# Softmax denominators one exponential later, and a new PE order where query slices meet

## The chip, the cores and the metric

The kernel runs on all 8 cores of one Trainium2 chip. Each core computes one half of the sequence of one of the 4 batch entries (2048 of 4096 rows of output), and no core talks to another. The metric is the time in device microseconds (us) of the slowest core. Engines are called by their short names: PE does matrix products (PEld is its weight load), ACT the activation functions, DVE the elementwise work, POOL small scalar work and some DMA issues, SP the other DMA issues.

## The reference

One transformer layer, in two steps:

```
x = x + attn(layernorm(x))        # q, k, v = h @ W + b, 8 heads of 128
    scores = q . k / 32           # per head, 4096 x 4096
    probs  = softmax(scores, over the LAST axis)
    ctx    = probs . v
x = x + ffn(layernorm(x))         # token-shift mix of x with the row before
    r = sigmoid(xr @ W_r.T); k = relu(xk @ W_k.T)**2
    out = r * (k @ W_v.T)
```

The layout of the scores is `bnmg`: query n, key m, head g. The last axis is the head, so the softmax runs over the 8 heads of one pair of query and key, not over the keys. The denominator is a sum of 8 exponentials, needed for each query and key, and the product with v then runs over all keys.

## The kernel before, in words

A first stage (to about 330 us) normalises x, projects q, k and v, keeps k (transposed, `kT`) and v (`vN`) on the chip and writes q to memory. The last stage (from about 1026 us) is the feed-forward part. Between them lies attention, which the change touches.

Attention takes the queries of a core in 9 slices of 228 (`NSL`, `W`). For each slice it walks over 32 tiles of 128 keys, so there are 288 steps n (`NIT`). One step has two halves of 4 heads:

- `scores(n, hf)` (L591): 4 matmuls of PE into PSUM.
- `exps(n, hf)` (L605): one exponential of ACT over 912 columns into the ring `eg`. It frees the PSUM that `scores(n+1, hf)` writes next, so PE waits for ACT there.
- Four steps make a batch b. DVE adds the heads: `sum1` (L619, once per two steps), `sum23` (L625, L628), which gives the denominators `den` of the batch.
- ACT forms the reciprocal as exp(-ln(den)): `log_den` (L635, Ln) and `recip` (L639). They belong to the batch before the one whose exponentials are running.
- `scale` (L645, two per batch, each for two steps) is DVE's product of the exponentials with the reciprocals.
- `ctx(m, hf)` (L656): 4 matmuls of PE with v, nine steps behind (`LAG`, m = n - 9). It waits for `scale`, and for the PSUM banks of the contexts.

The contexts of a slice pile up in four PSUM banks over 32 steps. At m % 32 = 31 the slice ends: ACT copies the banks out (`evacuate`, L671, four copies), PE transposes them in two halves (`turn`, L680), DVE copies each half out of PSUM again (`natural`, L687), POOL adds it to x in memory (`store_ctx`, L698). Only when `natural(q)` is done may `ctx` of the next slice write half q. There are 8 such slice ends within attention; the ninth lies in the tail and has an order of its own.

Nothing schedules this at run time: each engine executes its queue in the order in which the loop over n issues it. `ctx_order(m)` says which contexts PE does after the first half of the scores of a step and which after the second. In the steps after a slice end it holds the contexts back while the turns are done and catches up afterwards.

Of the kernel before, what the change touches and what calls it, by code (L numbers as in the profile page):

```python
# [97 lines left out]
def build_nc():  # L98
# [97 lines left out]
    def psap(off, dims):  # L196
        return bass.AP(ps, off, [[4096, 128]] + dims)
# [340 lines left out]
    def ahead_norm():  # L538
        norm_act("H")
        norm_act(0)  # L540
        norm_act(1)


    def attention(safe):
# [9 lines left out]
        def late_v(i):  # L554
            b, tt, dh = 4 + i % 4, i // 2, i % 2

            def pe(e):
                r = None
                for cj in range(8):
                    lhs, rhs, n = operands("V", 7, i, cj)  # L560
                    r = e.matmul(bank(b), lhs, rhs, start=(cj == 0), stop=(cj == 7))  # L561
                return r
            tok = P.op("tensor", [late[b]], pe)
            o = (28 + tt) * D + dh * 512
            late[b] = v_end[0] = P.op("vector", [tok], lambda e: e.tensor_tensor(
                vN[:, o:o + 512], bank(b), bvb[:, dh * 512:dh * 512 + 512], op=OP.add))

        def cast_wf(i):
            wi, r0 = i // 8, (i % 8) * 128
            wf_tok[wi] = P.dma("gpsimd", "d_wf%d" % wi, [s_pe[12 + 10 * i, 1]], lambda e: e.dma_start(  # L570
                wfd[wi].ap()[r0:r0 + 128, :], wf_h[wi].ap()[r0:r0 + 128, :]))
# [13 lines left out]
        def scores(n, hf):  # L585
            sl, k = n // 32, n % 32

            def pe(e):
                r = None
                for g in range(hf * 4, hf * 4 + 4):  # L590
                    r = e.matmul(ps[:, (g // 2) * 512 + (g % 2) * W:(g // 2) * 512 + (g % 2) * W + W],  # L591
                                 kT[:, k * D + g * 128:k * D + g * 128 + 128],
                                 qsl[sl % 2][:, g * W:(g + 1) * W], start=True, stop=True)
                return r
            toks = [q_load[sl], k_all]
            toks += [e_act[n - 1, hf]] if n else [bank_free[2 * hf], bank_free[2 * hf + 1]]
            s_pe[n, hf] = P.op("tensor", toks, pe)

        def exps(n, hf):
            o = (n % 2) * GW + hf * 4 * W  # L600
            dst = eg[(n // 2) % ring][:, o:o + 4 * W]
            free = c_pe.get((n - 2 * ring, 1))
            src = psap(hf * 1024, [[512, 2], [1, 2 * W]])
            tok = vs[0] if safe else s_pe[n, hf]
            e_act[n, hf] = P.op("scalar", [tok, free], lambda e: e.activation(  # L605
                dst, src, AF.Exp, scale=1.0 / 32.0))

        def guard(n):
            both = psap(0, [[512, 4], [W, 2], [1, W]])
            P.op("vector", [s_pe[n, 0], s_pe[n, 1], vs[0]], lambda e: e.tensor_reduce(  # L610
                mtree[:], psap(0, [[1, W], [512, 4], [W, 2]]), axis=AX.XY, op=OP.max), inc="vs")
            tok = ("vs", P.count["vs"])
            vs[0] = P.op("vector", [tok], lambda e: e.tensor_tensor(
                both, both, ap(mtree, 0, [[0, 4], [0, 2], [1, W]]), op=OP.subtract), inc="vs")
# [19 lines left out]
        def log_den(b):  # L634
            ln_tok[b] = P.op("scalar", [den_tok[b]], lambda e: e.activation(  # L635
                den[b % 2][:], den[b % 2][:], AF.Ln))

        def recip(b):
            r_tok[b] = P.op("scalar", [ln_tok[b], u_tok.get(2 * (b - 2) + 1)], lambda e: e.activation(  # L639
                rr[b % 2][:], den[b % 2][:], AF.Exp, scale=-1.0))  # L640
# [7 lines left out]
        def ctx(n, hf):  # L648
            k = n % 32
            src = eg[(n // 2) % ring]  # L650

            def pe(e):
                r = None
                for g in range(hf * 4, hf * 4 + 4):
                    o = 2048 + (g // 2) * 512 + (g % 2) * W
                    r = e.matmul(ps[:, o:o + W], vN[:, k * D + g * 128:k * D + g * 128 + 128],  # L656
                                 src[:, (n % 2) * GW + g * W:(n % 2) * GW + (g + 1) * W],
                                 start=(k == 0 and g % 2 == 0), stop=(k == 31 and g % 2 == 1))
                return r
            toks = [u_tok[n // 2], v_end[0]]  # L660
            if k == 0:
                if n:
                    toks.append(nat[n // 32 - 1, hf])
                else:
                    toks += [late[4 + 2 * hf], late[5 + 2 * hf]]
            c_pe[n, hf] = P.op("tensor", toks, pe)

        def evacuate(sl, hf, q):
            src = psap(2048 + hf * 1024 + q * HW, [[512, 2], [W, 2], [1, HW]])
            evac[sl, hf, q] = P.op("scalar", [c_pe[32 * sl + 31, hf], cx_out.get((sl - 1, q))],  # L670
                                   lambda e: e.activation(cx[q][:, hf * 4 * HW:(hf + 1) * 4 * HW], src, AF.Copy))  # L671

        def turn(sl, q):
            toks = [evac[sl, 0, 1], evac[sl, 1, q]]

            def pe(e):
                r = None
                for g in range(8):
                    o = 2048 + q * 1024 + g * 128
                    r = e.transpose(ps[0:HW, o:o + 128], cx[q][:, g * HW:(g + 1) * HW], identf[:])  # L680
                return r
            turned[sl, q] = P.op("tensor", toks, pe)
# [20 lines left out]
        def ctx_order(m):  # L703

            k = m % 32
            if m < 0:
                return (), ()
            if m < 32 or k > 3:
                return ((m, 0),), ((m, 1),)
            if k == 0:  # L710
                return ("turn", m // 32 - 1, 0), ()
            if k == 1:
                return ("turn", m // 32 - 1, 1), ((m - 1, 0),)
            if k == 2:
                return ((m - 2, 1), (m - 1, 0)), ((m - 1, 1),)
            return ((m - 1, 0), (m - 1, 1)), ((m, 0), (m, 1))

        for n in range(NIT + LAG):
            m = n - LAG
            b = n // 4  # L720
            j = n % 4
            prev = m // 32 - 1
            if n < NIT:
                one, two = ctx_order(m)
                scores(n, 0)
                if one and one[0] == "turn":
                    turn(*one[1:])
                else:
                    for mm, hf in one:
                        ctx(mm, hf)  # L730
                scores(n, 1)
                for mm, hf in two:
                    ctx(mm, hf)
                for i in {0: (0,), 1: (1,), 2: (2,), 3: (3,), 4: (4, 5), 5: (6, 7)}.get(n, ()):
                    late_v(i)
                if n >= 13 and (n - 13) % 10 == 0 and (n - 13) // 10 < 24:
                    cast_wf((n - 13) // 10)
                if safe:
                    guard(n)
                ends = m >= 0 and m % 32 == 31  # L740
                exps(n, 0)
                if ends:
                    for q in range(2):
                        evacuate(m // 32, 0, q)
                if n % 4 == 2 and b >= 1:
                    recip(b - 1)
                exps(n, 1)
                if ends:
                    for q in range(2):
                        evacuate(m // 32, 1, q)  # L750
                if n % 32 == 12:
                    copy_x(n // 32)
                if n % 4 == 1 and b >= 1:
                    log_den(b - 1)
                if n % 32 == 31 and n // 32 + 2 < NSL:
                    load_q(n // 32 + 2)
                ahead_dma(n)
            elif n == NIT + 1:
                ahead_norm()
                log_den(NB - 1)  # L760
                recip(NB - 1)
            if j == 1 and n < NIT:
                sum1(b, 0)
            if n < NIT and m >= 32 and m % 32 < 2:
                natural(prev, m % 32)
                store_ctx(prev, m % 32)
            ahead_stat(n)
            if j == 2 and 1 <= b <= NB:
                scale(b - 1, 0)
            if j == 3 and n < NIT:  # L770
                sum1(b, 1)
                sum23(b)
            if j == 3 and 1 <= b <= NB:
                scale(b - 1, 1)
            if n >= NIT:
                tail.append(m)
# [288 lines left out]
```

How the kernel before makes its waits and increments, by code:

```python
        def emit(e):  # L76
            for s, v in waits:
                e.wait_ge(s, v)
            r = fn(e)
            if sem is not None:
                r.then_inc(sem, 1)
# [8 lines left out]
        def emit(e):  # L90
            for s, v in waits:
                e.wait_ge(s, v)
            fn(e).then_inc(sem, 16)
# [710 lines left out]
        def emit(e):  # L804
            e.wait_ge(P.sems[flag_tok[0]], flag_tok[1])
            reg = e.alloc_register("over_" + eng)
            e.reg_load(reg, flag[0:1, 0:1])
            with e.If_eq(reg, 0):
                for fn in fast_q[eng]:
                    fn(e)
            with e.Else():
                for fn in safe_q[eng]:
                    fn(e)
# [179 lines left out]
    def finish(e):  # L993
        for name, value in done:
            e.wait_ge(P.sems[name], value)
```

## Time and profile before

| what | value |
|---|---|
| time, median of 3 runs | 1220.53 us (1219.24 to 1221.92) |
| the profiled execution | 1220.43 us |
| its span, slowest core (core 0) | 1218.9 us |
| spans of the 8 cores | 1212.9 to 1218.9 us |
| granted PE clock of the cores, mean | 0.974 to 0.978 of full speed |
| busy share of PE, DVE, ACT over the span | 84%, 75%, 72% |
| first and last Ln on ACT | 344.4 and 1016.5 us |

The shares are means over stages with different limits. In attention ACT and DVE are busy nearly all the time and PE is not; before and after it PE is. A row of the timeline gives start, duration, engine, line, operation, operands, how many instructions are merged in it, and in brackets how long the engine stood idle just before and what released it. Successive instructions of one engine overlap at their ends, so the distance of two starts is what an instruction costs in a full queue, not its duration.

### The profile page before, as it was taken

What the parts mean: (1) busy time and instruction counts of PE and PEld (TensorE: products, weight loads), DVE (VectorE), ACT (ScalarE), POOL (GpSimd) and SP (SyncE); (2) the same over time, 40 slices, a digit from 0 to 9 for tenths busy, and PEclk for the clock granted to TensorE, in tenths of its full rate; (3) what the DMA queues carried; (4) which work ended last, traced back from release to release, by engine and by line L of the source; (5) the groups of instructions that cost most, each with busy time, mean ns of one, the idle gap of its engine ahead of it and who ended that gap; (6) DMA issues with size and microseconds to landing.
All of it is one profiled execution on the core that took longest, in us unless ns stands there. A gap on an engine that the chain in (4) does not pass through costs nothing.

```text
span 1218.9 us, 20672 instructions; the slowest of 8 cores (1212.9 to 1218.9 us)
## 1 busy us (share of the span) xinstructions
PE 1020.2 (84%) x7514; PEld 693.3 (57%) x7514; DVE 909.5 (75%) x932; ACT 871.6 (72%) x1135; POOL 72.7 (6%) x144
## 2 busy tenths in 40 slices
PE   3899999989987877787877877877788775899998
PEld 1444444444456666666666666666666654565654
DVE  4614644546479899989999999899999986667755
ACT  3472242233379999999999999999999986666662
POOL 1200000011000000000000000000000010110000
PEclk9899999989999999999999999999999988999999
DMA  9391121233000222202213023220220554232201
GB/s 282 103 309 53 69 87 35 81 110 97 1 9 10 56 45 60 40 10 65 40 55 49 10 56 49 56 40 11 63 41 1 120 167 139 49 121 70 105 35 69
DMA packets 34500, 87.48 MB, mean 72 GB/s; under 512 B 16460, under 2 KB 16588, under 8 KB 33232
## 3 DMA queue, kind: packets, MB, share of 16 engines
q1 hardware_dynamic: 31040, 71.45, 19.0%
q0 software_dynamic: 3360, 14.70, 7.6%
q8 instruction: 62, 1.02, 0.4%
q14 instruction: 38, 0.31, 0.1%
HBM read 70.40 MB, written 36.73 MB: 88 GB/s over the span
## 4 chain that ended last, share of the span: by engine, by line
PE 68%; ACT 12%; issue 9%; DVE 6%; DMA 2%; SPq 1%; POOL 1%; DVEq 0%; ACTq 0%; POOLq 0%
PE ps L591 18%; PE ps L342 17%; PE ps L656 15%; ACT eg L605 6%; PE ps L901 5%; PE ps L915 5%; ACT rr L639 4%; PE ps L881 4%; DVE cx L687 2%; PE ps L680 1%; PE ps L356 1%; PE ps L561 1%; DMA kst<-wq 1%; DMA kst<-wk 1%; PE ps L281 1%
## 5 line engine op out<-in xcount | busy, mean ns | idle before, releaser
L605 ACT ACTIVATE eg<-ps 128x912 bf16<-128x912 f32 x576 | 510.8, 929 | 34.0 <-PE ps L591 33.4
L591 PE MATMUL ps<-qsl,kT 128*128 128x228 bf16 x2304 | 327.6, 266 | 112.4 <-ACT eg L605 111.8
L656 PE MATMUL ps<-eg,vN 128*128 128x228 bf16 x2304 | 322.7, 265 | 19.6 <-DVE cx L687 16.3
L591 PEld LDWEIGHTS ps<-qsl,kT 128*128 128x128 bf16 x2304 | 197.0, 98 | 199.2 <-issue 173.8
L645 DVE TENSOR_TENSOR eg<-eg,rr 128x3648 bf16<-128x3648 bf16 x144 | 295.4, 2052 | 7.0 <-ACT rr L639 7.0
L656 PEld LDWEIGHTS ps<-eg,vN 128*128 128x128 bf16 x2304 | 226.5, 99 | 31.5 <-issue 24.4
L619 DVE TENSOR_TENSOR d<-eg 128x1824 bf16<-128x1824 bf16 x144 | 159.0, 1104 | 34.0 <-ACT eg L605 32.7
L342 PE MATMUL ps<-xnT,wk 128*128 128x512 bf16 x448 | 103.3, 389 | 1.9 <-ACT xnT L285 1.3
L342 PE MATMUL ps<-wv,xnT 128*128 128x512 bf16 x448 | 99.3, 379 | 1.9 <-ACT wv L219 1.9
L316 DVE TENSOR_TENSOR vN<-ps,bvb 128x512 bf16<-128x512 f32 x56 | 37.0, 683 | 75.5 <-PE ps L342 75.5
L298 ACT ACTIVATE kT<-ps,cvecsb 128x512 bf16<-128x512 f32 x64 | 43.3, 687 | 67.4 <-PE ps L342 54.4
L625 DVE TENSOR_TENSOR d<-d 128x1824 bf16<-128x1824 bf16 x72 | 79.8, 1108 | 7.5
L628 DVE TENSOR_TENSOR den<-d 128x912 f32<-128x912 bf16 x72 | 79.8, 1108 | 7.5
L285 ACT ACTIVATE xnT<-ps 128x1024 bf16<-128x1024 bf16 x32 | 32.4, 1020 | 69.0 <-PE ps L281 69.0
L635 ACT ACTIVATE den<-den 128x912 f32<-128x912 f32 x72 | 69.3, 963 | 16.2 <-DVE den L628 16.2
L342 PEld LDWEIGHTS ps<-xnT,wk 128*128 128x128 bf16 x448 | 44.1, 100 | 54.3 <-issue 6.7
L342 PEld LDWEIGHTS ps<-wv,xnT 128*128 128x128 bf16 x448 | 43.5, 98 | 52.8 <-issue 2.3
L639 ACT ACTIVATE rr<-den 128x912 bf16<-128x912 f32 x72 | 69.0, 959 | 0.1
L901 PE MATMUL ps<-wrTs,xr 128*128 128x512 bf16 x256 | 60.5, 387 | 3.1 <-DVE xr L863 3.1
L304 ACT ACTIVATE qst<-ps,cvecsb 128x512 bf16<-128x512 f32 (+1 forms) x40 | 23.5, 602 | 50.3 <-PE ps L342 34.9
L886 ACT ACTIVATE rl<-ps 128x256 bf16<-128x256 f32 x64 | 24.5, 383 | 47.4 <-PE ps L881 47.4
L342 PE MATMUL ps<-xnT,wq 128*128 128x512 bf16 (+1 forms) x320 | 58.4, 336 | 0.0
(73 smaller groups left out, 892.4 us busy)
## 6 DMA issues: line engine op xcount, KB each, us to landing
xt<-x SPq DMA_DIRECT2D x26, 512.0 KB, 3.4
x<-x1d SPq DMA_DIRECT2D x17, 512.0 KB, 6.5
x1d<-x SPq DMA_DIRECT2D x9, 912.0 KB, 8.8
x1d<-cx POOLq DMA_DIRECT2D x18, 456.0 KB, 7.0
out<-x SPq DMA_DIRECT2D x16, 512.0 KB, 3.1
qd<-qst SPq DMA_DIRECT2D x5, 1024.0 KB, 3.9
kst<-wk SPq DMA_DIRECT2D x8, 512.0 KB, 12.6
kst<-wq SPq DMA_DIRECT2D x8, 512.0 KB, 16.6
```

Source lines behind the costliest of these rows:

```text
L342: r = e.matmul(bank(b, n), lhs, rhs, start=(cj == 0), stop=(cj == 7))
L591: r = e.matmul(ps[:, (g // 2) * 512 + (g % 2) * W:(g // 2) * 512 + (g % 2) * W + W], kT[:, k * D + g * 128:k * D + g * 128 + 128], qsl[sl ...
L605: e_act[n, hf] = P.op("scalar", [tok, free], lambda e: e.activation(dst, src, AF.Exp, scale=1.0 / 32.0))
L619: P.op("vector", [e_act[2 * q + 1, 1], den_tok.get(b - 1)], lambda e: e.tensor_tensor(d1[:, h * 8 * W:(h + 1) * 8 * W], ap(src, 0, [[GW, 2 ...
L625: t2 = P.op("vector", [t1], lambda e: e.tensor_tensor(ap(d1, 0, [[4 * W, 4], [1, 2 * W]]), ap(d1, 0, [[4 * W, 4], [1, 2 * W]]), ap(d1, 2 * ...
L628: den_tok[b] = P.op("vector", [t2, r_tok.get(b - 2)], lambda e: e.tensor_tensor(den[b % 2][:], ap(d1, 0, [[4 * W, 4], [1, W]]), ap(d1, W, ...
L635: ln_tok[b] = P.op("scalar", [den_tok[b]], lambda e: e.activation(den[b % 2][:], den[b % 2][:], AF.Ln))
L639: r_tok[b] = P.op("scalar", [ln_tok[b], u_tok.get(2 * (b - 2) + 1)], lambda e: e.activation(rr[b % 2][:], den[b % 2][:], AF.Exp, scale=-1.0))
L645: u_tok[q] = P.op("vector", [r_tok[b]], lambda e: e.tensor_tensor(dst, dst, ap(rr[b % 2], h * 2 * W, [[W, 2], [0, 8], [1, W]]), op=OP.mult))
L656: r = e.matmul(ps[:, o:o + W], vN[:, k * D + g * 128:k * D + g * 128 + 128], src[:, (n % 2) * GW + g * W:(n % 2) * GW + (g + 1) * W], star ...
L901: r = e.matmul(bank(b), xr[cp][:, cj * 256 + tt * 128:cj * 256 + tt * 128 + 128], wrT[:, cj * D + dh * 512:cj * D + dh * 512 + 512], start ...
L915: r = e.matmul(bank(b), kact[cp][:, dj * 256 + tt * 128:dj * 256 + tt * 128 + 128], wvT[:, dj * D + dh * 512:dj * D + dh * 512 + 512], sta ...
```

## The change

Two things, both of order alone. No instruction is added or taken away, and none changes its size.

1. `log_den(b - 1)` was issued behind both exponentials of the batch's second step; now it stands between the two exponentials of the third step. `recip(b - 1)` stood between those; now it follows them.
2. After a slice end, PE does both score halves of a step ahead of a turn (the turn stood between them). The first contexts of the new slice come one step later (at k = 2, 3, 4, one tile each, in place of k = 1, 2, 3), and the rest is caught up at k = 5, the step in which Ln and the reciprocal stand.

```diff
         def ctx_order(m):
             k = m % 32
-            if m < 0:
+            if m < 0 or (m >= 32 and k < 2):
                 return (), ()
-            if m < 32 or k > 3:
+            if m < 32 or k > 5:
                 return ((m, 0),), ((m, 1),)
-            if k == 0:
-                return ("turn", m // 32 - 1, 0), ()
-            if k == 1:
-                return ("turn", m // 32 - 1, 1), ((m - 1, 0),)
             if k == 2:
-                return ((m - 2, 1), (m - 1, 0)), ((m - 1, 1),)
-            return ((m - 1, 0), (m - 1, 1)), ((m, 0), (m, 1))
+                return (), ((m - 2, 0), (m - 2, 1))
+            if k == 3:
+                return ((m - 2, 0),), ((m - 2, 1),)
+            if k == 4:
+                return ((m - 2, 0),), ((m - 2, 1),)
+            return ((m - 2, 0), (m - 2, 1), (m - 1, 0)), ((m - 1, 1), (m, 0), (m, 1))
...
                 scores(n, 0)
-                if one and one[0] == "turn":
-                    turn(*one[1:])
-                else:
-                    for mm, hf in one:
-                        ctx(mm, hf)
+                for mm, hf in one:
+                    ctx(mm, hf)
                 scores(n, 1)
+                if m >= 32 and m % 32 < 2:
+                    turn(prev, m % 32)
...
                 if n % 4 == 2 and b >= 1:
+                    log_den(b - 1)
+                exps(n, 1)
+                if n % 4 == 2 and b >= 1:
                     recip(b - 1)
-                exps(n, 1)
...
-                if n % 4 == 1 and b >= 1:
-                    log_den(b - 1)
```

ACT's queue over one batch, at the start of attention (L605 is an exponential, L635 the Ln on `den`, L639 the reciprocal into `rr`, `eg_102` the ring buffer of the batch's third and fourth step). Before:

```order
L605 ACTIVATE eg_101<-ps 128x912 x4
L635 ACTIVATE den_96<-den_96 128x912
L605 ACTIVATE eg_102<-ps 128x912
L639 ACTIVATE rr_94<-den_96 128x912
L605 ACTIVATE eg_102<-ps 128x912 x3
L605 ACTIVATE eg_103<-ps 128x912 x4
```

and now:

```order
L605 ACTIVATE eg_101<-ps 128x912 x4
L605 ACTIVATE eg_102<-ps 128x912
L635 ACTIVATE den_96<-den_96 128x912
L605 ACTIVATE eg_102<-ps 128x912
L639 ACTIVATE rr_94<-den_96 128x912
L605 ACTIVATE eg_102<-ps 128x912 x2
```

Both moved back by one exponential; the pattern of neighbours stays exponential, Ln, exponential, reciprocal, exponential.

PE's queue in the steps after a slice end (L591 scores, 4 matmuls a half; L680 a turn; L656 contexts; `eg_103` and `eg_104` hold the first four tiles of the new slice). Before:

```order
L591 MATMUL ps<-qsl_93,kT 128x228 x4
L680 MATMUL ps<-identfsb,cx_105 114x128 x8
L591 MATMUL ps<-qsl_93,kT 128x228 x8
L680 MATMUL ps<-identfsb,cx_106 114x128 x8
L591 MATMUL ps<-qsl_93,kT 128x228 x4
L656 MATMUL ps<-eg_103,vN 128x228 x4
L591 MATMUL ps<-qsl_93,kT 128x228 x4
L656 MATMUL ps<-eg_103,vN 128x228 x8
L591 MATMUL ps<-qsl_93,kT 128x228 x4
L656 MATMUL ps<-eg_103,vN 128x228 x4
L591 MATMUL ps<-qsl_93,kT 128x228 x4
L656 MATMUL ps<-eg_104,vN 128x228 x8
```

and now, from the same place:

```order
L591 MATMUL ps<-qsl_93,kT 128x228 x8
L680 MATMUL ps<-identfsb,cx_105 114x128 x8
L591 MATMUL ps<-qsl_93,kT 128x228 x8
L680 MATMUL ps<-identfsb,cx_106 114x128 x8
L591 MATMUL ps<-qsl_93,kT 128x228 x8
L656 MATMUL ps<-eg_103,vN 128x228 x8
L591 MATMUL ps<-qsl_93,kT 128x228 x4
L656 MATMUL ps<-eg_103,vN 128x228 x4
L591 MATMUL ps<-qsl_93,kT 128x228 x4
L656 MATMUL ps<-eg_103,vN 128x228 x4
```

Each turn stands behind a whole step of scores, and the first context behind three steps. The catching up follows a few rows on, at k = 5 (`eg_99` holds the new slice's fifth and sixth tile):

```order
L656 MATMUL ps<-eg_104,vN 128x228 x4
L591 MATMUL ps<-qsl_93,kT 128x228 x4
L656 MATMUL ps<-eg_104,vN 128x228 x8
L656 MATMUL ps<-eg_99,vN 128x228 x4
L591 MATMUL ps<-qsl_93,kT 128x228 x4
L656 MATMUL ps<-eg_99,vN 128x228 x12
L591 MATMUL ps<-qsl_93,kT 128x228 x4
```

Three half contexts stand between the two score halves of that step and three behind the second; before, the step k = 3 caught up with two and two. DVE's, POOL's and SP's queues keep their order.

## Rows read from the trace of the kernel before

**Rows 1.** The page: span, and each engine's busy time, share, instructions.
```profile
span 1218.9 us, 20672 instructions; the slowest of 8 cores (1212.9 to 1218.9 us)
...
PE 1020.2 (84%) x7514; PEld 693.3 (57%) x7514; DVE 909.5 (75%) x932; ACT 871.6 (72%) x1135; POOL 72.7 (6%) x144
```

**Rows 2.** Waits of the whole span: total us, times, longest.
```profile
ACT eg L605 <- PE ps L591: 33.4, 72, 2.5
...
ACT den L635 <- DVE den L628: 16.2, 46, 1.4
```

**Rows 3.** Timeline of ACT over one batch: start us, duration us, operation.
```profile
467.19 0.96 ACT L635 ACTIVATE den<-den 128x912 f32<-128x912 f32 x1 [0.28 <-DVE den L628]
468.07 0.91 ACT L605 ACTIVATE eg<-ps 128x912 bf16<-128x912 f32 x1
468.88 0.95 ACT L639 ACTIVATE rr<-den 128x912 bf16<-128x912 f32 x1
469.73 6.10 ACT L605 ACTIVATE eg<-ps 128x912 bf16<-128x912 f32 x7
476.10 0.97 ACT L635 ACTIVATE den<-den 128x912 f32<-128x912 f32 x1 [0.28 <-DVE den L628]
```

**Rows 4.** Timeline of DVE over the same batch.
```profile
467.02 2.05 DVE L645 TENSOR_TENSOR eg<-eg,rr 128x3648 bf16<-128x3648 bf16 x1
468.99 1.10 DVE L619 TENSOR_TENSOR d<-eg 128x1824 bf16<-128x1824 bf16 x1
...
472.48 1.11 DVE L619 TENSOR_TENSOR d<-eg 128x1824 bf16<-128x1824 bf16 x1 [0.42 <-ACT eg L605]
...
474.90 1.11 DVE L628 TENSOR_TENSOR den<-d 128x912 f32<-128x912 bf16 x1
475.93 2.05 DVE L645 TENSOR_TENSOR eg<-eg,rr 128x3648 bf16<-128x3648 bf16 x1
```

**Rows 5.** Timeline of PE in the same batch, behind the Ln.
```profile
469.12 0.55 PE L591 MATMUL ps<-qsl,kT 128*128 128x228 bf16 x4 [1.11 <-ACT eg L605]
...
470.79 0.56 PE L591 MATMUL ps<-qsl,kT 128*128 128x228 bf16 x4 [0.72 <-ACT eg L605]
471.19 0.56 PE L656 MATMUL ps<-eg,vN 128*128 128x228 bf16 x4
471.61 0.56 PE L591 MATMUL ps<-qsl,kT 128*128 128x228 bf16 x4
```

**Rows 6.** Waits of ACT from 499 to 518 us, one slice end.
```profile
ACT eg L605 <- PE ps L591: 1.8, 5, 0.6
```

**Rows 7.** Timeline of ACT at that slice end.
```profile
502.35 0.99 ACT L605 ACTIVATE eg<-ps 128x912 bf16<-128x912 f32 x1
503.77 0.93 ACT L605 ACTIVATE eg<-ps 128x912 bf16<-128x912 f32 x1 [0.43 <-PE ps L591]
...
517.14 1.76 ACT L605 ACTIVATE eg<-ps 128x912 bf16<-128x912 f32 x2
```

**Rows 8.** Timeline of PE (turn) and DVE (natural, next scale) there.
```profile
502.23 1.06 PE L680 MATMUL ps<-identfsb,cx 128*114 128x128 f32 x8 [1.60 <-ACT cx L671]
...
505.90 2.35 DVE L687 COPY cx<-ps 114x1024 f32<-114x1024 f32 x2
...
508.17 2.05 DVE L645 TENSOR_TENSOR eg<-eg,rr 128x3648 bf16<-128x3648 bf16 x1
```

**Rows 9.** Stretches of 12 us: busy by engine, PE clock, DMA share, GB/s.
```profile
348.00:360.00 12.00, 9.05 (x67) 6.31 (x68) 10.50 (x8) 11.56 (x14) 0.00 (x0) 0.86 0.01 2
...
996.00:1008.00 12.00, 8.93 (x68) 6.73 (x65) 10.79 (x12) 9.17 (x11) 1.49 (x2) 0.86 0.50 150
```

**Rows 10.** Timeline of ACT: a batch with a lower clock, a late Ln.
```profile
530.97 2.65 ACT L605 ACTIVATE eg<-ps 128x912 bf16<-128x912 f32 x3 [0.59 <-PE ps L591]
533.52 0.95 ACT L635 ACTIVATE den<-den 128x912 f32<-128x912 f32 x1
...
985.65 0.96 ACT L635 ACTIVATE den<-den 128x912 f32<-128x912 f32 x1 [1.42 <-DVE den L628]
```

## The prediction

> **What bounds the kernel now.** I read the page first: PE has the largest busy share, DVE and ACT follow [rows 1]. That is a mean over three stages and decides nothing, because the change touches only attention. So I went to the waits: ACT is kept waiting by PE's scores (33.4 us in all) and, 46 times, by DVE's denominators ahead of an Ln (16.2 us) [rows 2]. Then the timelines of one batch. ACT does 8 exponentials, an Ln and a reciprocal in 8.91 us, from one Ln to the next (467.19 to 476.10), and stands idle for 0.28 us of it, ahead of the Ln [rows 3]. DVE has one gap of 0.42 us in the same 8.91, waiting for an exponential [rows 4]. PE has two, 1.11 and 0.72 us, both waiting for ACT [rows 5]. So in a steady batch ACT sets the pace, in a ring with DVE: the last exponential of a batch releases DVE's last `sum1`, that releases `sum23`, and the Ln waits for its result. What ACT stands idle is lost for good, as ACT has no slack elsewhere; that is the reader's key to everything below.
>
> **Part 1, Ln and reciprocal one exponential later.** Seven exponentials in a row take 6.10 us and the last one 0.91, so they follow one another every (6.10 - 0.91)/6 = 0.865 us [rows 3]. The last of them starts at 469.73 + 5.19 = 474.92, and the Ln comes at 476.10: 1.18 us later. Where no wait stands between, an Ln follows 0.82 us behind an exponential's start (the third of three from 530.97 starts at 532.70, the Ln at 533.52) [rows 10]. So the wait costs 0.36 us a batch, 0.28 idle and 0.08 of lost overlap. The neighbours of each instruction stay the same, so the other distances hold: Ln to exponential 0.88, to reciprocal 0.81, to the next exponential 0.85 [rows 3]. A batch would take 8.91 - 0.36 = 8.55 us.
>
> Is the denominator then in time? It becomes ready 0.09 us ahead of the Ln now (474.90 + 1.11 = 476.01) [rows 4]; with one more exponential in front, ACT asks for it at least 0.5 us later than it comes. What turns late instead is the reciprocal, which DVE's first `scale` of the batch needs. The new ring: reciprocal's end to `scale` 0.11 (as an exponential's end at 472.37 to the `sum1` at 472.48), `scale` to `sum1` 1.97, two steps of the sum 2.42, the last one 1.11, to the Ln 0.09: 5.70 [rows 3, 4]; then Ln, exponential, reciprocal to its end 0.88 + 0.81 + 0.95 = 2.64. That is 8.34 us, under 8.55 by 0.21. DVE's own work is 8.91 - 0.42 = 8.49 [rows 4], under 8.55 by 0.06. Both fit, narrowly, so ACT keeps the pace at 8.55.
>
> The change also makes PE wait where it did not. Set one Ln at 0, the next at 8.55. The second `scale` of the batch starts at 2.64 + 0.11 + 1.97 + 2.42 + 1.03 = 8.17 and ends at 10.22, while the score half ahead of its first context is issued already at 8.75 (now the exponential that frees it runs ahead of the next Ln). PE stands from 9.15 to 10.32 with the other half of the scores queued behind the waiting context. That half goes out at 10.74 and is done by 11.4; its exponential comes at about 11.96, because the Ln, an exponential and the reciprocal lie between. So 0.6 us of cover remain, and PE's two gaps are about 1.17 and 0.55 us in place of 1.11 and 0.72. Nothing is lost.
>
> How many batches gain: of the 46 waits 42 are of 0.27 or 0.28 us; the four others are in the last batches, three near 1.4 (one is in [rows 10]), where DVE carries layer-norm statistics too and sets an 11 us batch. Those I leave at nothing. 42 x 0.36 = 15.1 us. Bounds: nothing, if DVE's narrow margin is used up, and 15.1.
>
> **Part 2, the slice end.** I count the steps as at the first slice end: 40 ends the slice, 41 and 42 have the turns, 46 catches up. From the first exponential of step 41 (502.35) to the second of step 46 (517.14) ACT takes 14.79 us [rows 7]. Between these two starts lie seven distances from exponential to exponential (7 x 0.865 = 6.06) and two full groups with Ln and reciprocal (0.82 + 0.88 + 0.81 + 0.85 = 3.36 each): 12.77 in a full queue. So 2.01 us are lost, of which 1.75 are five waits for scores [rows 6]; the first, 0.43, is the score half that stands behind a turn [rows 7].
>
> With the new order the second scores of step 41 go ahead of the turn (502.23 [rows 8]), so their exponential comes at 503.21 instead of 503.77, and at the distances above ACT runs on unhindered to 509.17, where step 44 begins. In the meantime DVE's two `natural` start at about 505.93, 1.13 apart as now [rows 8], and end at 508.27. PE's second context half needs that: it goes out at 508.37, takes 0.42 [rows 5], and only then come the scores of step 44, at 508.80; they need 0.55 and 0.10 to release ACT, so it waits from 509.17 to about 509.45. The next Ln needs a denominator that DVE has at 513.70, behind `natural`, a `scale` at 508.2 and a sum; ACT asks for it at 513.73: 0.06 more. The catching up (three half contexts of 0.42 between two score halves) leaves the second half at 513.86, done by 514.51, while Ln and the exponential keep ACT until 514.66: covered by 0.15. So about 0.35 of the 2.01 us come back, and 1.66 are saved at each of 8 slice ends: 13.3 us. If that cover of 0.15 is gone, up to three half contexts (1.26 us) come onto the path and eat most of it; bounds 0 and 2.01 x 8 = 16.1.
>
> **The PE clock.** Of the 55 stretches of 12 us from 348 to 1008 us, eleven have a granted clock of 0.86 to 0.88, that is a spell at the lower of the two levels (1.2 instead of 2.4 GHz) within a stretch that is otherwise at full clock; the first and the last are shown [rows 9]. One such batch takes 9.98 us (523.54 to 533.52) instead of 8.91, with the scores late twice by 0.59 [rows 10]; against 8.55 it costs 1.43 us. These batches have no wait ahead of the Ln and gain nothing. I assume as many of them as now. What PE's gaps look like supports that: 1.72 us in place of 1.83 per batch.
> The Trainium skill ("TensorE: Matmul & The Clock Gate", section "A second HAM failure mode: psum-queue depth-cycling") speaks against the change: small PE pauses between groups of matmuls can make the clock go down and up again and again. The trace agrees in so far as such spells are there, in eleven of 55 stretches [rows 9]; the rule's result is the third rival below.
>
> **Sum.** 15.1 + 13.3 = 28.4 us off the profiled execution's own 1220.43 (span 1218.9 and 1.5 around it; the median of the runs, 1220.53, is the same within 0.01%): 1192.
>
> **Rivals.**
> - DVE becomes the bound. For: 0.06 us of margin in 8.55, and DVE now waits for the reciprocal instead of ACT for the denominator. Against: the ring as added up has 0.21 to spare. Halfway, 8.73 a batch: 42 x 0.18 = 7.6 saved, 1220.4 - 7.6 - 13.3 = 1199.5.
> - The slice end gives nothing, because the contexts start one step later behind `natural` and the delay runs on into the catch-up: 1220.4 - 15.1 = 1205.3. For: covers of 0.15 us. Against: PE has gaps of over a microsecond in each following batch.
> - PE's clock falls more often: ACT's faster pace puts the gaps closer together, and if it fell in every second of some 60 steady batches, there would be 30 spells in place of about 9, 21 x 1.43 = 30.0 more: 1222, slower. It decides from 20 additional spells. Against: shorter gaps in sum.
> - The reverse, no spells in the steady batches: 8 fewer, 11.4 us less, 1181.
> - Hardly any change, because another wait that the trace doesn't show takes both parts: 1220.
>
> **How the numbers follow.** Forecast 1192 with 0.60 (its own range 1186 to 1197); DVE as bound 0.12; slice end 0.08; no spells 0.12; hardly any change 0.03; more spells 0.05. The range from 1180 to 1206 takes in the first four and leaves out the last two. A measurement here tells 0.2% (2.4 us) from no change: faster 0.92, same 0.03, slower 0.05.
>
> **What would show it.** In the changed kernel the waits of the Ln for `den` shrink from 46 to a handful of the last batches; Ln to Ln is 8.55 us in a steady batch; DVE's `scale` shows short waits for `rr`, and contexts waits of about 1.1 us for `scale`. At a slice end the exponentials' waits for scores fall from 1.75 to about 0.3 us, on the first half of the fourth step. Wrong would be: 8.7 or more from Ln to Ln with DVE without a gap; waits of over 1 us at the slice ends; more than twenty 12 us stretches with a clock under 0.95.

## The result and the profile after

The changed kernel takes 1179.67 us (median of 6 runs, 1179.28 to 1180.40) against 1220.32 us before: a ratio of 0.967, 95% interval 0.9655 to 0.968. The forecast was 1192, its range 1180 to 1206; the direction was right, the gain of 40.7 us lies above the 28.4 that were forecast, and the time 0.3 us under the range. It falls almost on the price given to the fourth rival, that the PE clock would no longer fall in the steady batches (1181); the range ended 1 us below that price.

The profiled execution took 1180.06 us. Its page begins so (compare [rows 1]):

```profile
span 1178.5 us, 20626 instructions; the slowest of 8 cores (1175.0 to 1178.5 us)
...
PE 1010.1 (86%) x7468; PEld 685.0 (58%) x7514; DVE 905.8 (77%) x932; ACT 864.9 (73%) x1135; POOL 72.8 (6%) x144
```

The work is the same, the waits are not. Its waits over the whole span, the two kinds of [rows 2] and the two new ones:

```profile
PE ps L656 <- DVE eg L645: 62.0, 59, 1.9
...
ACT eg L605 <- PE ps L591: 15.9, 27, 2.5
...
DVE eg L645 <- ACT rr L639: 4.2, 3, 2.2
ACT den L635 <- DVE den L628: 2.1, 4, 0.6
```

The Ln waits 4 times instead of 46, and the exponentials wait 27 times for scores instead of 72. The contexts now wait for `scale` in nearly every batch; that is the new wait which the prediction placed on PE and priced at nothing.

One steady batch of ACT (answers to [rows 3]), from Ln to Ln:

```profile
471.45 0.96 ACT L635 ACTIVATE den<-den 128x912 f32<-128x912 f32 x1
472.30 0.92 ACT L605 ACTIVATE eg<-ps 128x912 bf16<-128x912 f32 x1
473.11 0.96 ACT L639 ACTIVATE rr<-den 128x912 bf16<-128x912 f32 x1
473.96 6.11 ACT L605 ACTIVATE eg<-ps 128x912 bf16<-128x912 f32 x7
479.97 0.95 ACT L635 ACTIVATE den<-den 128x912 f32<-128x912 f32 x1
```

No bracket stands in it: ACT is never idle, and the period is 8.52 us (8.55 forecast, 8.91 before). DVE in the same batch (answers to [rows 4]):

```profile
471.06 2.05 DVE L645 TENSOR_TENSOR eg<-eg,rr 128x3648 bf16<-128x3648 bf16 x1
473.04 1.10 DVE L619 TENSOR_TENSOR d<-eg 128x1824 bf16<-128x1824 bf16 x1
474.18 2.06 DVE L645 TENSOR_TENSOR eg<-eg,rr 128x3648 bf16<-128x3648 bf16 x1
476.15 1.10 DVE L619 TENSOR_TENSOR d<-eg 128x1824 bf16<-128x1824 bf16 x1
...
478.57 1.11 DVE L628 TENSOR_TENSOR den<-d 128x912 f32<-128x912 bf16 x1
479.60 2.05 DVE L645 TENSOR_TENSOR eg<-eg,rr 128x3648 bf16<-128x3648 bf16 x1
```

DVE has no bracket left either (the 0.42 us are gone), but a little slack: its first `scale` starts at 474.18, 0.11 us behind the end of the reciprocal (473.11 + 0.96), and 1.14 behind the `sum1` ahead of it, where 1.01 is the distance in a full queue (468.99 to 470.00 before). So DVE waits a little for ACT's reciprocal, and ACT for nothing. The denominator is ready at 479.68, 0.29 us ahead of the Ln. As 0.09 of that is needed, 0.20 is spare; the ring as added up gave 0.21. PE in the same batch (answers to [rows 5]):

```profile
471.69 0.56 PE L591 MATMUL ps<-qsl,kT 128*128 128x228 bf16 x4
473.26 0.56 PE L656 MATMUL ps<-eg,vN 128*128 128x228 bf16 x4 [1.02 <-DVE eg L645]
...
474.05 0.56 PE L656 MATMUL ps<-eg,vN 128*128 128x228 bf16 x4
475.04 0.56 PE L591 MATMUL ps<-qsl,kT 128*128 128x228 bf16 x4 [0.43 <-ACT eg L605]
```

By the brackets PE pauses 1.02 and 0.43 us, 1.45 in all, instead of 1.11 and 0.72, 1.83 in all. At the slice end that corresponds to [rows 7], ACT:

```profile
496.10 2.71 ACT L605 ACTIVATE eg<-ps 128x912 bf16<-128x912 f32 x3
498.71 0.96 ACT L635 ACTIVATE den<-den 128x912 f32<-128x912 f32 x1
...
503.17 4.38 ACT L605 ACTIVATE eg<-ps 128x912 bf16<-128x912 f32 x5 [0.19 <-PE ps L591]
507.48 0.97 ACT L635 ACTIVATE den<-den 128x912 f32<-128x912 f32 x1
```

One wait of 0.19 us is left of five with 1.75. It stands where the prediction put it, in the fourth step behind the slice's end, behind the context half that waits for DVE's second `natural`:

```profile
502.12 0.56 PE L656 MATMUL ps<-eg,vN 128*128 128x228 bf16 x4 [0.54 <-DVE cx L687]
502.51 0.56 PE L591 MATMUL ps<-qsl,kT 128*128 128x228 bf16 x4
```

And the clock: of the stretches of 12 us between 360 and 948 us none on core 0 has a granted clock below 1.00; before there were eight with 0.86 to 0.88. In the last batches it still falls (columns as in [rows 9]):

```profile
528.00:540.00 12.00, 10.42 (x96) 8.49 (x96) 11.65 (x9) 12.00 (x15) 0.51 (x1) 1.00 0.10 16
...
948.00:960.00 12.00, 8.50 (x64) 6.75 (x64) 10.79 (x11) 9.84 (x12) 1.49 (x2) 0.86 0.23 56
```

Where the time went, from Ln to Ln on core 0 (72 Ln, 71 distances):

| distances | before | after | difference |
|---|---|---|---|
| 42 steady batches | 8.91 us each | 8.525 | 42 x 0.385 = 16.2 us |
| 8 steady batches with a spell of lower clock | 9.89 to 10.02, sum 79.5 | 8.525, sum 68.2 | 11.3 |
| 8 slice ends, two batches each | 20.70 | 18.99 | 8 x 1.71 = 13.7 |
| the first and the last four | | | 1.2 |

The sum of the table is 42.4 us. Ahead of the first Ln 4.1 us are lost (it stands behind an exponential now) and behind the last one 2.1 are gained: 40.4, the difference of the spans.

One remark on the times that follow: in many runs of e1 to e9, and of the kernel before beside them, some cores of a die had a lower clock and took longer (in the traces cores 4 and 5 of e2 and e4, 0 and 1 of e6), so the times given are those of the other runs, and the verdicts rest on the rows.

### The profile page after: what moved, and what is told of

Same layout as the page of the kernel before. It is cut to its first block, busy times and chain, and to the rows that moved or that the text cites. A ratio compares the mean times of both kernels' runs of the same rounds, so it can differ in the third digit from the quotient of the medians.

```text
span 1178.5 us, 20626 instructions; the slowest of 8 cores (1175.0 to 1178.5 us)
## 1 busy us (share of the span) xinstructions
PE 1010.1 (86%) x7468; PEld 685.0 (58%) x7514; DVE 905.8 (77%) x932; ACT 864.9 (73%) x1135; POOL 72.8 (6%) x144
## 3 DMA queue, kind: packets, MB, share of 16 engines
q8 instruction: 62, 1.02, 0.4%
## 4 chain that ended last, share of the span: by engine, by line
PE 57%; ACT 19%; issue 10%; DVE 8%; DMA 2%; SPq 1%; POOL 1%; ACTq 0%; DVEq 0%; POOLq 0%
PE ps L342 17%; PE ps L591 14%; PE ps L656 9%; ACT eg L605 8%; PE ps L900 5%; PE ps L914 5%; ACT den L635 5%; ACT rr L639 5%; PE ps L880 4%; DVE cx L687 2%; DVE d L619 1%; PE ps L356 1%; DVE eg L645 1%; DMA kst<-wq 1%; PE ps L561 1%
## 5 line engine op out<-in xcount | busy, mean ns | idle before, releaser
L605 ACT ACTIVATE eg<-ps 128x912 bf16<-128x912 f32 x576 | 508.6, 931 | 15.9 <-PE ps L591 15.9
L656 PE MATMUL ps<-eg,vN 128*128 128x228 bf16 x2304 | 316.1, 262 | 66.4 <-DVE eg L645 62.0
L591 PE MATMUL ps<-qsl,kT 128*128 128x228 bf16 x2304 | 323.0, 262 | 47.1 <-ACT eg L605 46.5
L656 PEld LDWEIGHTS ps<-eg,vN 128*128 128x128 bf16 x2304 | 220.0, 98 | 87.5 <-issue 81.7
L591 PEld LDWEIGHTS ps<-qsl,kT 128*128 128x128 bf16 x2304 | 195.5, 97 | 126.8 <-issue 104.1
L635 ACT ACTIVATE den<-den 128x912 f32<-128x912 f32 x72 | 68.9, 958 | 2.1 <-DVE den L628 2.1
L639 ACT ACTIVATE rr<-den 128x912 bf16<-128x912 f32 x72 | 69.3, 962 | 0.1
```

## The experiments

A spell is a short fall of PE's clock to its lower level, as in [rows 10]. The parts of the change were to be told apart, and the spells explained. Theory G: PE's pauses within a batch bring the spells, and the change made the pauses shorter. Theory P, the rival: the spells come from how the period of a batch or slice falls against something else that is periodic, and the change moved that period.

A batch with a spell of lower clock shows in the distance of two Ln: it is over 0.9 us longer than its neighbours. They are counted on all 8 cores of each run, among the 50 steady batches of a core; the three long batches at the end, where DVE carries layer-norm statistics, are left out. PE's pauses are those of one steady batch, by the brackets.

| kernel | steady batch, us | PE's pauses in it, us | steady batches with a spell, by core | slice end, us (with a spell) |
|---|---|---|---|---|
| before | 8.91 | 1.11 + 0.72 | 8 9 8 7 8 8 7 7 | 20.70 (22.2, 1 of 64) |
| after | 8.52 | 1.02 + 0.43 | none | 18.99 (none of 64) |
| e1, Ln alone | 8.52 | 1.02 + 0.43 | none | 20.79 (22.43, 15 of 64) |
| e2, slice ends alone | 8.91 | 1.11 + 0.72 | 11 11 10 11 9 5 9 10 | 19.58 (3 of 64 are longer) |
| e3, before, pauses filled | 8.91 | 0.75 + 0.52 | 1 1 2 2 1 1 2 1 | 20.70 (22.3, 25 of 64) |
| e4, after, less PE work | 8.52 | 1.03 + 0.81 | 5 6 6 5 5 6 8 7 | 18.99 (none of 64) |
| e7, Ln two later | 8.53 and 8.87 | 1.58 and 1.91 | 1 4 4 1 1 4 4 4 | 20.53 (21.9, 17 of 64) |

The granted clock bears the count out. From the second batch of attention to the last long ones, the traces of the 8 cores show 63 falls before, none in the changed kernel, and 15, 79, 36, 48 and 43 in e1, e2, e3, e4 and e7. None is in e5, e6, e8 and e9, which all keep the changed order of the steady batches.

**e1, the first part alone.**

```diff
                 if n % 4 == 2 and b >= 1:
+                    log_den(b - 1)
+                exps(n, 1)
+                if n % 4 == 2 and b >= 1:
                     recip(b - 1)
-                exps(n, 1)
...
-                if n % 4 == 1 and b >= 1:
-                    log_den(b - 1)
```

> Part 1 alone: Ln and reciprocal one exponential later, the order at the slice ends as before. Theory G (the clock stays up because PE's pauses in a batch are shorter: 1.02 and 0.43 us in the changed kernel instead of 1.11 and 0.72): no spells of a lower clock in the steady batches, Ln to Ln 8.53 us, slice ends still 20.7 less the Ln shift: 1220.3 - 16.2 (42 x 0.385) - 11.3 (8 spells) = about 1193 us. Theory P (the spells depend on how the period of a slice falls against something periodic, and they went because both parts together changed that period): the slice takes about 72 us instead of 70, spells can stay: 8 of them give 1204 us.

Shortest runs 1197.58 and 1199.28 us against 1218.35 and 1219.77 before: 20.6 us saved (ratio 0.978, 95% interval 0.966 to 0.991). The steady batches are those of the changed kernel, on all cores without a spell. Of the 5 us that the forecast of 1193 lacks, 3 are spells at slice ends, one or two a core, 1.64 us each, which the kernel before had only once on its 8 cores. The first Ln, 3.0 us later than before (mean of the cores), takes a part too.

**e2, the second part alone** (the new `ctx_order` and `turn`, the Ln and the reciprocal in their old places).

> Part 2 alone: the new order at the slice ends, Ln and reciprocal as before. Theory G: PE's pauses in a steady batch stay 1.11 and 0.72 us, so the spells stay, about one a slice; two batches at a slice end take 19.0 instead of 20.7 us: 1220.3 - 8 x 1.7 = 1206.7 us. Theory P: a slice of 73.5 instead of 75.2 us falls differently, spells may go: 1206.7 - 8 x 1.07 = 1198 us. If both parts only work together, 1220.

Shortest run 1213.05 us: 5.3 us saved against the shortest before, not 13.6 (ratio 0.986, 95% interval 0.976 to 0.996). The spells stayed, even somewhat more of them, as theory G says. And a slice end saves only 1.12 us (19.58) where it saves 1.71 together with the first part. ACT in e2 on core 0 shows what takes the rest (timeline at the second slice end):

```profile
507.46 3.48 ACT L605 ACTIVATE eg<-ps 128x912 bf16<-128x912 f32 x4 [0.25 <-PE ps L591]
511.48 0.97 ACT L635 ACTIVATE den<-den 128x912 f32<-128x912 f32 x1 [0.54 <-DVE den L628]
```

The Ln waits 0.54 us for a denominator that DVE makes late, behind the two `natural`. With the Ln one exponential later this wait is gone: the slice end needs the first part.

**e3, the kernel before with PE's pauses filled.** The small matmuls accumulate into PSUM columns that nothing reads.

```diff
+        def fill(n, hf, count):
+            sl, k = n // 32, n % 32
+            bnk = 4 + 2 * hf
+
+            def pe(e):
+                r = None
+                for i in range(count):
+                    r = e.matmul(ps[:, bnk * 512 + 2 * W:bnk * 512 + 512],
+                                 kT[:, k * D + (i % 8) * 128:k * D + (i % 8) * 128 + 128],
+                                 qsl[sl % 2][:, 0:512 - 2 * W], start=False, stop=False)
+                return r
+            P.op("tensor", [], pe)
...
+                if n >= 32 and n % 4 == 3 and 6 <= m % 32 <= 30:
+                    fill(n, 0, 14)
                 scores(n, 0)
...
+                if n >= 32 and n % 4 == 3 and 6 <= m % 32 <= 30:
+                    fill(n, 1, 8)
                 scores(n, 1)
```

> The kernel before, with 22 small matmuls (56 columns each, into PSUM columns that nobody reads) put into PE's two pauses of the steady batches, 14 in the longer and 8 in the shorter; nothing else changes, so ACT's pace stays 8.91 us a batch. Theory G: the pauses shrink to about a third, the spells of lower clock go, each batch that had one gets 1.07 us shorter: 1220.3 - 8 x 1.07 = 1211.7 us. Theory P: same period, same spells: 1220 us. If the small matmuls don't fit into the pauses, slower than 1220.

PE on core 0, one batch (L606 is the filling):

```profile
472.50 0.52 PE L606 MATMUL ps<-qsl,kT 128*128 128x56 bf16 x14
473.77 0.55 PE L591 MATMUL ps<-qsl,kT 128*128 128x228 bf16 x4 [0.75 <-ACT eg L618]
...
474.56 0.37 PE L606 MATMUL ps<-qsl,kT 128*128 128x56 bf16 x8
475.44 0.56 PE L591 MATMUL ps<-qsl,kT 128*128 128x228 bf16 x4 [0.52 <-ACT eg L618]
```

The filling was smaller than expected: the pauses are 0.75 and 0.52 us, 1.27 in all, not a third. That was enough. At the old pace of 8.91 us the spells left every batch that was filled; the one or two left per core lie in the first slice, most of which was not filled. Theory P, by which the period decides, forecast them unchanged. The time moved less than forecast (shortest run 1215.84 against 1218.35; by the runs alone no difference is shown, ratio 0.996, 95% interval 0.990 to 1.003), because new spells came at slice ends, about three a core at 1.65 us. The slice ends have the same order in both kernels.

**e4, the changed kernel with one half context in eight left out**, so the output lacks that part.

```diff
                 for mm, hf in two:
-                    ctx(mm, hf)
+                    if mm % 4 == 2 and hf == 1:
+                        c_pe[mm, 1] = c_pe[mm, 0]
+                    else:
+                        ctx(mm, hf)
```

> The changed kernel, one of the eight half contexts of a batch left out (the second half of every third tile; the output lacks it). ACT's work and pace stay, PE's pause behind that place grows by 0.42 us to about 0.85, the sum of both pauses to 1.87, as much as before the change (1.83). Theory G: spells of lower clock come back in steady batches, 1.43 us each; with one a slice 1179.7 + 8 x 1.43 = 1191 us, with more of them more. Theory P: the period is the same 8.53 us, no spells: 1179 to 1180 us.

PE in a batch without a spell, then ACT in one with a spell, both on core 0, and the 12 us around that one (columns as in [rows 9], granted clock 0.86):

```profile
476.52 0.56 PE L656 MATMUL ps<-eg,vN 128*128 128x228 bf16 x4 [1.03 <-DVE eg L645]
...
478.29 0.56 PE L591 MATMUL ps<-qsl,kT 128*128 128x228 bf16 x4 [0.81 <-ACT eg L605]
```
```profile
372.16 0.93 ACT L605 ACTIVATE eg<-ps 128x912 bf16<-128x912 f32 x1 [0.59 <-PE ps L591]
373.68 2.66 ACT L605 ACTIVATE eg<-ps 128x912 bf16<-128x912 f32 x3 [0.59 <-PE ps L591]
```
```profile
366.00:378.00 12.00, 9.59 (x74) 7.38 (x71) 11.20 (x8) 10.66 (x14) 0.00 (x0) 0.86 0.02 4
```

The pauses are 1.03 and 0.81 us, 1.84 in all, and the spells are back, 5 to 8 a core, at the same pace of 8.52 us. The two waits of 0.59 us are the mark that such a batch has in [rows 10]. So the kernel with less work is the slower one: median span of cores 0 to 3 1184.4 us, against 1176.3 for the changed kernel in e5. Theory G is right in that, theory P, by which the period alone decides, wrong. But not all of G's picture holds: the spells did not come once a slice; on core 0 three followed each other in the first slice and two in the fifth, and the other six of the eight full slices had none.

**e5, the changed kernel once more**, as the reference of e6 and e7.

> The changed kernel once more, as the reference for the next two on the same chip: 0.967 of the kernel before (1180 us where that takes 1220), no steady batch with a spell of lower clock on any core.

Four of six runs took 1179.19 to 1179.97 us; no spell in any steady batch of the 8 cores, every slice end 18.98 to 19.00.

**e6, a wait of the last batches moved.** In three of the last batches DVE waits for POOL's power, ahead of a tiny instruction (L515).

```diff
-            if n == NIT - 15 + 4 * i:
+            if n == NIT - 13 + 4 * i:
                 nbias_op(t)
```

> The changed kernel, with one small DVE instruction of the last batches (the bias of the layer norm, which waits about 0.9 us for POOL) moved behind the next scale, by when POOL is done. If DVE's own queue sets the 10.98 us of the last three long batches, each gets about 0.9 us shorter: 1179.7 - 2.7 = 1177 us. If something else sets them (the contexts that wait for scale, or ACT), nothing changes.

The long batches went from 10.98 to 10.61 us, less than half of what was expected. POOL and DVE in the changed kernel (core 0), then in e6 (core 4):

```profile
952.36 0.57 POOL L248 TENSOR_TENSOR rstd<-veps,mhalf 128x1 f32<-128x1 f32 x1
...
953.03 0.16 DVE L515 SCALAR_TENSOR_TENSOR nbias<-mv,rstd 128x1 f32<-128x1 f32 x1 [0.90 <-POOL rstd L248]
```
```profile
948.67 2.17 POOL L248 TENSOR_TENSOR rstd<-veps,mhalf 128x1 f32<-128x1 f32 x1
...
948.36 2.05 DVE L645 TENSOR_TENSOR eg<-eg,rr 128x3648 bf16<-128x3648 bf16 x1
950.94 0.16 DVE L515 SCALAR_TENSOR_TENSOR nbias<-mv,rstd 128x1 f32<-128x1 f32 x1 [0.53 <-POOL rstd L248]
```

POOL's power takes 2.17 instead of 0.57 us when DVE's `scale` runs beside it, so the result is still late. The shortest run was 1178.43 us, 0.8 less than the shortest of e5; the gain is shown by the rows, not by that one run.

**e7, Ln and reciprocal two exponentials later** (`log_den` behind both exponentials of the third step, `recip` between those of the fourth). The first `scale` is issued a step later too, as it needs the reciprocal; DVE's order stays.

```diff
                 exps(n, 0)
+                if n % 4 == 3 and b >= 1:
+                    recip(b - 1)
...
-                if n % 4 == 2 and b >= 1:
-                    log_den(b - 1)
                 exps(n, 1)
                 if n % 4 == 2 and b >= 1:
-                    recip(b - 1)
+                    log_den(b - 1)
...
-            if j == 2 and 1 <= b <= NB:
+            if j == 3 and 1 <= b <= NB:
                 scale(b - 1, 0)
```

> The changed kernel with Ln and reciprocal two exponentials later than before instead of one. By the sum of the prediction the score half behind the waiting context had 0.6 us of cover; one more exponential (0.865 us) takes it away, so one exponential of each batch waits about 0.27 us for its scores: Ln to Ln about 8.8 us, 1179.7 + 54 x 0.27 = about 1194 us. Rival: only the denominator's lateness counted, and more room for it is harmless: 8.53 us and 1180 us.

PE and ACT on core 4:

```profile
469.22 0.55 PE L656 MATMUL ps<-eg,vN 128*128 128x228 bf16 x4 [1.91 <-DVE eg L645]
```
```profile
470.27 6.11 ACT L605 ACTIVATE eg<-ps 128x912 bf16<-128x912 f32 x7 [0.23 <-PE ps L591]
...
508.35 4.38 ACT L605 ACTIVATE eg<-ps 128x912 bf16<-128x912 f32 x5 [1.09 <-PE ps L591]
513.38 0.93 ACT L605 ACTIVATE eg<-ps 128x912 bf16<-128x912 f32 x1 [0.64 <-PE ps L591]
```

The cover is gone as added up: PE waits 1.91 us for `scale`, and the exponential behind the reciprocal waits for its scores. It does so in every second batch (8.53 and 8.87 in turn), which the sum didn't see, so the mean is 8.70 instead of 8.8. The slice ends became worse too (20.53 instead of 18.99), which neither side had forecast. The last two rows show where: the first contexts of the slice wait 1.56 and 0.57 us for DVE's two `natural`, and the exponential of the fourth step 1.09 for the scores behind them; and the Ln no longer stands between the two exponentials of the step that catches up, so that ACT waits 0.64 there. Spells came back too, 1 to 4 a core in steady batches and at 17 of 64 slice ends. The shortest run took 1209.04 us, where 1194 was expected, 30 more than the changed kernel. Of the three distances tried one exponential is the best, and later is not safer.

**e8, the instruction of e6 behind the second scale.**

```diff
-            if n == NIT - 15 + 4 * i:
+            if n == NIT - 12 + 4 * i:
                 nbias_op(t)
```

> The changed kernel, with the layer norm's small DVE instruction of the last batches moved behind the second scale of its batch instead of only the first. In the run before, POOL's power took 2.17 instead of 0.57 us beside a scale, so DVE still waited 0.53 us for it and only 0.37 us a batch was won (10.61 instead of 10.98). Behind the second scale POOL is long done: 3 batches at about 10.1 us, 1179.7 - 2.7 = 1177.0 us. If POOL's slower power is then waited for elsewhere, 1178.5.

No wait is left in front of it:

```profile
946.98 0.15 DVE L515 SCALAR_TENSOR_TENSOR nbias<-mv,rstd 128x1 f32<-128x1 f32 x1
```

The three batches take 9.76 and twice 9.96 us, better than the 10.1 expected, so 3.2 are saved there. Five of six runs took 1175.62 to 1177.99 us, median 1177.46, 1.9 less than the four of e5. Ratio to before 0.9645 (0.9632 to 0.9658).

**e9, e8 with the first Ln of attention in its old place** (`b > 1` in the two new conditions, and the two old lines kept for `b == 1`).

> The same, and the first Ln and reciprocal of attention alone back in their old place. There ACT waits for PE's late v products anyway (2.49 us ahead of the next exponential), and the Ln lay in that wait for nothing; the changed order puts it behind it. The exponential of step 10 came 1.69 us later than before the change, 0.65 of it from the stage before: 1.0 us to be had, 1176.0 us. If the wait for the v products is only handed on, 1177.0 us.

The changed kernel, then e9, at the start of attention on ACT:

```profile
347.64 0.93 ACT L605 ACTIVATE eg<-ps 128x912 bf16<-128x912 f32 x1 [2.49 <-PE ps L591]
348.46 0.95 ACT L635 ACTIVATE den<-den 128x912 f32<-128x912 f32 x1
```
```profile
343.74 0.96 ACT L635 ACTIVATE den<-den 128x912 f32<-128x912 f32 x1
346.34 0.93 ACT L605 ACTIVATE eg<-ps 128x912 bf16<-128x912 f32 x1 [1.64 <-PE ps L591]
```

The Ln lies in the wait for PE again, which is then 1.64 us long instead of 2.49. Four of six runs took 1175.15 to 1176.29 us, median 1175.82; ratio to before 0.9635 (0.962 to 0.965). That is faster than both kernels. It is 1.6 less than e8, but the runs of the two overlap, so that their order is likely and not shown.

## Why the prediction was right and wrong

**The Ln's wait: right.** 42 batches, 0.36 us each forecast, 0.385 measured, 16.2 instead of 15.1 us. e1 shows it alone. ACT keeps the pace, as the rows of ACT without a bracket show; the rival that DVE becomes the bound did not come about, though DVE has only about 0.1 us to spare in a batch. One remark on the way was wrong: ACT was to ask for the denominator at least 0.5 us after it came, and it does so 0.29 after; the ring that was added up next has it right.

**The new PE wait: right.** The context starts 1.57 us behind the scores ahead of it (471.69 to 473.26), 1.17 more than the 0.40 of a full queue, as forecast, and ACT doesn't notice. The cover of 0.6 us fits e7, where one more exponential (0.865) turned it into a wait on ACT.

**The slice ends: right in size, and partly by the first part.** 1.66 us each were forecast, 1.71 measured, with 0.19 left of the 0.28 forecast for the fourth step and no wait of the Ln. What the prediction treated as two separate terms isn't: e2 saves 1.12 alone, because the Ln then waits 0.54 us for the denominator, and in e1 the slice end gains nothing (20.79). The sum was right because the replay had used the Ln's new place.

**The PE clock: this step failed.** It said "I assume as many of these as now", that is, as many steady batches with a spell. There were 8 on the profiled core and then none; that is the 11.3 us by which the sum was short (28.4 + 11.3 and 1.5 from the two other terms make 41.2, less 0.8 at the two ends of attention). The prediction had the means to doubt it. It set PE's new pauses, 1.72 us, against 1.83 and took that for no change, but the two are counted in different ways. Its 1.17 and 0.55 are the starts' distances less those of a full queue, and so measured they came out (1.17 and 0.57). The 1.11 and 0.72 are the profile's brackets, which count from the end of the last matmul. These rows of the kernel before, with those of [rows 5], give the old pauses the first way:

```profile
467.46 0.56 PE L656 MATMUL ps<-eg,vN 128*128 128x228 bf16 x4
...
469.51 0.55 PE L656 MATMUL ps<-eg,vN 128*128 128x228 bf16 x4
```

From 467.46 to 469.12 and from 469.51 to 470.79, less 0.42 each, are 1.24 and 0.86, 2.10 in all against 1.74 now; by the brackets it is 1.83 against 1.45. Either way the pauses fell by nearly as much as the batch, as they must where PE's work per batch is the same. The runs show that these pauses decide: at the old pace the spells go when the pauses are filled to 1.27 us (e3), and at the new pace they come back when the pauses are widened to 1.84 (e4); e1 without spells, and e2 and e7 with them, fit. The rule of the Trainium skill that was cited ("TensorE: Matmul & The Clock Gate", section "A second HAM failure mode: psum-queue depth-cycling") names small pauses as the cause of clock falls, and e3 and e4 agree with it; it spoke against the change only as long as the pauses were taken to stay. With the pauses counted alike, the rival without spells would have deserved more than its 0.12.

**What stays open.** The pauses decide whether spells can come in the steady batches, but not when. In e4 they came in rows in two slices and in none of six. At the slice ends of e1 and e3, which have the old order, they appeared in 15 and 25 of 64, in the kernel before in one of 64. That something in how the batches fall in time takes part is likely; no run here separates it. Nor do the runs tell the sum of the pauses from PE's work in a batch, which change together in e3 and e4; the longer pause alone it is not, as e4 leaves that at 1.03 us.

## What to carry to other kernels

Where one engine sets the pace, every wait in its row is time, and what stands idle beside it shrinks by the same amount: work that out for each idle engine before assuming that its side effects stay. A small PE pause in a stage that PE doesn't bound can still cost time through the clock, as it did here, so count the batches with a spell before and forecast their number as a term of its own. Compare pauses only when both are counted in the same way. Moving an instruction later to give its input time works as far as its consumers have cover; add up that cover first, since one step too far (e7) cost 30 of the 41 us that the change had won.

## What the runs showed of the hardware

- Leaving out PE work made the kernel slower: e4 does one half context in eight less, ACT's pace is unchanged at 8.52 us, and cores 0 to 3 take 8 us longer, because the clock falls again in 5 to 8 batches a core at 1.4 us each.
- Filling pauses works on the clock: with 22 small matmuls a batch in PE's pauses, 62 steady batches with a spell on 8 cores became 11, all in the first slice (e3). Each matmul took about 0.03 us of a pause, and none of ACT's time. But 25 slice ends had a spell then, instead of one.
- POOL's power on a 128x1 operand takes 0.57 us alone (the changed kernel) and 2.17 us beside DVE's 128x3648 product of two operands; it ended 0.43 us behind it (e6). The Trainium skill ("SBUF — State Buffer", section "SBUF: two separate sides") says that DVE and POOL share a port pair, which an instruction of DVE that reads two inputs from SBUF holds to its end against one of POOL that reads SBUF. The rows agree: POOL's started 0.31 us behind DVE's and ended only behind it.
